# Six more drives of the selective scan on ScalarE and GpSimd, and the last pair's first result turned among the experts

### What does this kernel compute?

```python
def _L1_attn_ref(x, A_log, W_B, W_C, W_delta, b_delta, D_param):
    delta = softplus(einsum('bld,ed->ble', x, W_delta) + b_delta)
    Bt = einsum('bld,nd->bln', x, W_B)
    Ct = einsum('bld,nd->bln', x, W_C)
    dA = exp(delta[..., None] * -exp(A_log))
    x_db = (x * delta)[..., None] * Bt[:, :, None, :]     # the "drive"
    h = da * h + xdb                                      # scan over 735 steps
    y = einsum('bdn,bn->bd', h, c)
    return y + x * D_param

h = h + _L1_attn_ref(_layernorm(h), ...)
h = h + _L1_ffn_ref(_layernorm(h), ...)                   # 8 experts, top 2
```

### What does the change do?

In the first pair the drives of lanes 2, 7 and 14 go to ScalarE and GpSimd (before: none). In the last pair those of lanes 1, 3, 5, 8, 10, 11, 12 and 14 do (before: 1, 3, 5, 7 and 14). The result of the last pair's first row is no longer turned and added at lane 13, but after the experts' unit 2 on TensorE and unit 3 on VectorE; that of its second row moves from unit 2 to unit 3 on TensorE and unit 4 on VectorE. There the variance of the experts' next pair comes after the router's steps instead of before.

```diff
-POOL_LANES = [q * LANES + k for q in range(1, B // 2) for k in ((1, 3, 8) if q < B // 2 - 1 else (1, 3, 5, 7, 14))]
+POOL_LANES = [q * LANES + k for q in range(B // 2) for k in ((2, 7, 14) if q == 0 else (1, 3, 8) if q < B // 2 - 1 else (1, 3, 5, 8, 10, 11, 12, 14))]
...
-    turns.append((13, "y", 2 * q))
+    if q < B // 2 - 1:
+        turns.append((13, "y", 2 * q))
...
-                if n == 2:
-                    bank_turn("y", B - 1)
+                if n in (2, 3):
+                    bank_turn("y", B - 4 + n)
...
-                    if k == 13:
+                    if k == 13 and q < B // 2 - 1:
                         add_rows(2 * q)
...
                 dve.tensor_tensor(halves(gs[:, n % 2, :]), halves(gl[:, n % 2, :]), ps[:, 4:6, 0:HALF], ALU.mult).then_inc(gated_vec, 1)
-                if n == 2:
-                    add_rows(B - 1)
                 if q == 1 and k == 0:
                     route(q + 2, "sum")
-                if q < 2 and k == 2:
-                    route(q + 2, "var")
                 if q < B // 2 - 1:
                     for name in MOE_VEC_AT.get(k, []):
                         route(q + 1, name)
+                if n in (3, 4):
+                    add_rows(B - 5 + n)
+                if q < 2 and k == 2:
+                    route(q + 2, "var")
```

### What does the profiler show before the change?

How to read it: one execution, slowest core, us unless ns; L and a number is a source line. 1 busy time by engine, 2 the same in 40 slices (tenths; PEclk the granted TensorE clock), 3 DMA queues, 4 the chain that set the end, 5 groups by cost and what they waited for, 6 DMA issues and landing times.

```text
span 727.5 us, 11131 instructions
## 1 busy us (share of the span) xinstructions
PE 519.8 (71%) x3843; PEld 299.0 (41%) x3843; DVE 510.1 (70%) x762; ACT 294.7 (41%) x596; POOL 372.9 (51%) x306
## 2 busy tenths in 40 slices
PE   4996488683454039999986568577678757788986
PEld 2554377541121028888863212222223222244432
DVE  4234557777756328888986598799998889756553
ACT  1222332541231026666745354364364443345442
POOL 3013412225556620002777899887787796755230
PEclk9998698786776559999997597797796675599998
DMA  7221675000000083003213211001001000000001
GB/s 169 65 73 52 227 246 154 0 1 15 17 23 22 23 162 61 0 0 84 44 35 88 56 31 27 23 10 34 21 6 36 22 1 1 0 1 1 22 22 41
DMA packets 42967, 34.82 MB, mean 48 GB/s; under 512 B 29474, under 2 KB 37990, under 8 KB 42929
## 3 DMA queue, kind: packets, MB, share of 16 engines
q1 hardware_dynamic: 37904, 26.74, 14.3%
q0 software_dynamic: 5024, 7.59, 4.1%
HBM read 19.23 MB, written 11.07 MB: 42 GB/s over the span
## 4 chain that ended last, share of the span: by engine, by line
PE 42%; DVE 25%; POOL 14%; issue 12%; ACT 4%; DMA 2%; SPq 0%; DVEq 0%; POOLq 0%; ACTq 0%
PE ps L955 6%; PE ps L699 5%; PE ps L938 4%; POOL front L559 4%; DVE rear L2087 3%; POOL rear L659 3%; PE ps L1148 2%; PE ps L1088 2%; PE ps L1179 2%; PE ps L1097 2%; POOL sorted_dram L537 2%; DVE front L2087 2%; DVE rear L2047 2%; PE ps L868 2%; DVE front L2111 1%
## 5 line engine op out<-in xcount | busy, mean ns | idle before, releaser
L1097 PE MATMUL ps<-front,mid 96*128 96x512 bf16 (+1 forms) x256 | 74.4, 404 | 55.4 <-DVE rear L2047 36.7
L559 POOL DMA_INDIRECT front<-y_dram,sli x56 | 63.0, 1125 | 95.8 <-DMA y_dram<-front 80.6
L1902 DVE TENSOR_TENSOR mid<-ps,mid 128x768 f32<-128x768 f32 x80 | 72.6, 949 | 22.5 <-PE ps L938 22.4
L659 POOL TENSOR_TENSOR rear<-rear 128x736 f32<-128x736 f32 x43 | 77.8, 1815 | 17.9 <-PE ps L1088 11.5
L537 POOL DMA_INDIRECT sorted_dram<-rows,sli x56 | 55.7, 994 | 38.2 <-issue 15.8
L2087 DVE TENSOR_TENSOR_SCAN rear<-ps,rear 128x736 f32<-128x736 f32 x43 | 72.0, 1679 | 1.6 <-issue 1.1
L1515 ACT ACTIVATE ps<-ps,mid 128x736 f32<-128x736 f32 x64 | 54.3, 849 | 46.4 <-PE ps L1097 46.2
L1097 PEld LDWEIGHTS ps<-front,mid 96*128 96x128 bf16 x256 | 23.0, 111 | 107.6 <-issue 71.8
L955 PE MATMUL ps<-mid 128*64 128x128 f32 x960 | 60.8, 277 | 0.0
L2047 DVE TENSOR_TENSOR rear<-ps,rear 128x736 f32<-128x736 f32 x53 | 48.8, 921 | 11.9 <-PE ps L1097 8.8
L955 PEld LDWEIGHTS ps<-mid 128*64 128x64 f32 x960 | 53.1, 139 | 0.0
(11 more groups left out here) (316 smaller groups left out, 1133.2 us busy)
## 6 DMA issues: line engine op xcount, KB each, us to landing
rear<-in_tree SPq DMA_DIRECT2D x1, 6144.0 KB, 20.1
front<-rear SPq DMA_DIRECT2D x36, 92.0 KB, 2.1
sorted_dram<-rear POOLq DMA_DIRECT2D x1, 3280.0 KB, 14.1
front<-sorted_dram SPq DMA_DIRECT2D x3, 984.0 KB, 10.6
mid<-in_x SPq DMA_DIRECT2D x8, 187.5 KB, 4.1
mid<-in_x SPq DMA_DIRECT2D x8, 187.2 KB, 4.6
xi_dram<-xn SPq DMA_DIRECT2D x8, 183.8 KB, 2.1
front<-xi_dram SPq DMA_DIRECT2D x8, 183.8 KB, 3.0
```

The lines of the kernel that those rows point to most:

```text
L559: pool.indirect_dma_start(out=yg[:, i, :], out_offset=None, in_=y_dram[0:TILE * STORE_AT[i // SPAN + 1], :], in_offset=bass.IndirectOffset ...
L659: pool.tensor_tensor(hc[:, n % 4, :], hs_of(n), crep[:, n // 8 % 2, :], ALU.mult).then_inc(hc_pool, 1)
L1097: last = pe.matmul(wide_ps[:, base + lo:base + hi], sel, stk[q % 2][:, lane // 4, k * SW + lo:k * SW + hi], start=True, stop=True)
L1902: dve.tensor_tensor(zz[:, 2 * p + i, :].rearrange("p (c t) -> p c t", c=CH), ps[:, 2 * i:2 * i + 2, :].rearrange("p a c -> p (a c)")[:, 0: ...
```

### How long did it take before?

| | |
|---|---|
| median of 3 runs | 733.13 us (732.68 to 738.64) |
| profiled execution | 729.79 us, span 727.5 us |
| busy: PE / DVE / ACT / POOL | 519.8 / 510.1 / 294.7 / 372.9 us |
| first pair's lanes, first to last scan start | 411.56 to 465.53 us |
| last pair's lanes, first to last scan start | 571.16 to 632.59 us |
| experts, to the end | about 633 us to 727.5 us |

### What did the forecast say?

The prediction took GpSimd as the limit in the first pair and VectorE in the last. Its terms, +5.1 - 2.5 + 1 = +3.6 us, gave 736.5 us, with a range of 731.5 to 740.5 us.

### What happened to the run time?

Change in run time: +0.56%.

The changed kernel takes 738.76 us (median of 20 runs, 737.3 to 742.69) against 733.93 us before (20 runs, 731.27 to 738.9). The ratio is 1.0056, 95% interval 1.0034 to 1.0077: slower by half a per cent.

The account below looks back on a forecast made before the run.

Parts of the forecast that it names:

- first pair +5.1 us: First pair: three new products ahead of the second low part in GpSimd's order start the next pair about 5.1 us later.
- last pair -2.5 us: Last pair: about 4 us freed on VectorE, but three more GpSimd products; the experts start only about 2.5 us earlier.
- experts +1 us: Experts: one more TensorE turn, an add behind a gated product, a 1.88 us wait gone; put at 1 us lost.
- the way to the other side: Later stages' GpSimd idle 2.77 and 0.48 us covers most lag, the last pair's 4 us reach the end: about 730 us.
- 3.4 us of lag at the read-out of lane 8: First pair: the products for lanes 2 and 7 make GpSimd lag by about 3.4 us at what it calls the eighth read-out.
- 1.75 us for the third product: First pair: the third new GpSimd product adds 1.75 us to the lag ahead of the second low part.
- three drives fewer are worth 0.6 and 0.85 us on VectorE: Last pair: of three drives leaving VectorE, two are worth about 0.6 and 0.85 us, one falls away into a wait.
- The row's add out of the lanes, 2.69 us freed: Last pair: leaving the first row's add out from between the lanes frees 2.06 + 0.63 us on VectorE.

### Why was the prediction right, and where it was wrong?

The prediction was 736.5 us, 731.5 to 740.5, from three terms: first pair +5.1 us, last pair -2.5 us, experts +1 us. The measured 738.76 us, beside 733.93 us before (ratio 1.0056, 1.0034 to 1.0077), lies in the range. The main cause of the outcome was named: in the first pair GpSimd, not VectorE, sets the time, and three more products of about 1.75 us stand in its order ahead of the second low part, the last of the next pair's operands that GpSimd prepares, for which the next pair waits. With these three drives alone the kernel took 738.64 us beside 733.11 us before (ratio 1.0071, 1.0043 to 1.01). That is as much as the whole change costs.

That the total came so near is in part luck. With everything but the first pair's drives the kernel took 736.38 us beside 733.11 us (ratio 1.0024, 1.0001 to 1.0047), a loss of 1.8 us by the ratio and 3.3 us by the medians where the sum had a gain of 1.5 us. By the ratios the first pair's drives (5.2 us) and the rest (1.8 us) make 7 us; the whole change took 4.1 us more by the ratio, 4.8 by the medians. The two parts add up to more than the whole, by no more than the intervals allow, and the runs do not show whether they overlap or only scatter. (Small slips beside this: 733.13 + 3.6 is 736.7 us, and the terms of the way to the other side, 5.1 - 3.25 - 4 + 1, give 732 us and not 730.)

**First pair, +5.1 us: right.** The stretch from the first scan to the next pair's first drive went from 53.13 to 58.35 us, 5.22 more, in the changed kernel and in the one with these drives alone. The three products are 5.2 us too: the whole of them went through. The prediction split this into 3.4 us of lag at the read-out of lane 8 (it calls it the eighth; it is the ninth) and 1.75 us for the third product. The two parts were off and made up for each other: at that read-out the lag was 4.2 us (442.81 against 437.62 us, less 0.97 at the start), and 1.0 us came behind it, as a long fetch of 1.6 us stood behind that read-out before and stands in front of it after.

**GpSimd's later idle times as cover: rightly left as the other side.** The prediction's strongest way to the other side was that GpSimd's idle times at the start of the second pair would take up its lag. They were 2.77 and 0.48 us before, and 2.78 and 0.48 after. Such idle time is in front of work that itself waits for the low part, so it moves with it and holds no slack.

**Last pair, -2.5 us: wrong, sign included.** The experts were to start 2.5 us earlier; in the trace of the changed kernel their first gated product (VectorE's first product in the experts) comes 67.9 us after the scan of lane 0, against 64.6 before, so 3.4 us later. The step that failed is that three drives fewer are worth 0.6 and 0.85 us on VectorE. With the last pair's drives changed alone the kernel took 736.63 us beside 733.11 us (ratio 1.0024, 0.9997 to 1.0051), and the stretch from the scan of lane 0 to that of lane 13 took 54.98 us instead of 50.92. By the runs' time that is 1.8 us by the ratio and 3.5 us by the medians. Two things were left out of the sum:

- Beside GpSimd's products VectorE's operations with both operands in SBUF take longer. With lanes 10, 11 and 12 given to GpSimd and nothing else changed, the second scaling of the router's tokens took 3.67 us instead of 1.14, and three steps behind it 1.65, 1.69 and 1.39 us instead of 0.27, 0.27 and 1.63. A product of 0.92 us was bought off VectorE with one of 1.75 us on GpSimd that holds VectorE up elsewhere: the stretch grew by 1.94 us. The Trainium skill, page "SBUF — State Buffer", section "Who interferes with whom", says that a VectorE instruction with two SBUF inputs contends with a GpSimd instruction that reads SBUF, and that a reduction never does. The trace agrees with both: the operations named have two inputs in SBUF, and the TENSOR_REDUCE of 0.27 us between the held steps kept its 0.27.
- A lane's copy does more than save VectorE a product, it also frees x's one PSUM bank early. With lane 8 on GpSimd instead of lane 7, and nothing else changed, the kernel took 736.16 us beside 733.69 us (ratio 1.0046, 1.001 to 1.0082): TensorE waited 2.90 us for lane 7's drive, which stood behind the router's centring of 1.75 us, and the drive of lane 9 waited 2.36 us for TensorE. The stretch between the scans of lanes 5 and 9 grew by 2.07 us. The sum held nothing for it.

In the whole change less is lost than by the two alone: between the scans of lanes 5 and 9 it lost 1.23 us (14.73 us against 13.50), between those of lanes 9 and 12 it lost 1.07 us (16.02 against 14.95). That is 2.3 of the 4.1 us; the rest is under what stays open.

**The row's add out of the lanes, 2.69 us freed: the mechanism right, the size off.** The first row's result is no longer added between the last pair's lanes. With this move alone the kernel took 732.64 us beside 733.11 us (ratio 0.9984, 0.9963 to 1.0005). Of the 2.69 us VectorE kept 0.7; the rest went into the router's weights, which now stand beside GpSimd's products (1.72 and 1.77 us instead of 0.17 and 0.27, less a step before them that took 0.50 instead of 1.54).

**Experts, +1 us: about right in size, wrong in place.** The cost was expected where the two moved adds stand, among the first units. From the first gated product to the fifth the time hardly changed (12.97 us before, 12.65 after). With the move alone that stretch took 14.3 us in its one trace, where TensorE's granted clock stood at half until 3.4 us after the first gated product. Among the later ones, in all three traces with the moved turn, one interval between gated products is 3.71 or 3.72 us, where those without have 2.80: 0.92 us, at the third expert pair's weights. There a TENSOR_SCALAR of 0.17 us takes 1.08 beside a GpSimd scaling that is now late. From the fifth to the ninth product the five traces whose experts are unchanged differ among themselves by 2.3 us (10.6 to 12.9 us), so the 1.7 us between before and after there are not shown to be part of the change.

What stays open: the last pair's stretch is 4.1 us longer in every trace that has all its new drives, but 1.8 of the 4.1 us lie at the scans of lanes 4 and 5, ahead of any changed drive. There the granted clock of TensorE rose about 7 us later, 12.5 us after the scan of lane 0 instead of 5.3. Before:

```profile
571.16:577.16 6.00, 4.62 (x16) 1.15 (x14) 5.93 (x15) 2.72 (x5) 5.53 (x4) 0.56 0.00 0
577.16:583.16 6.00, 4.76 (x24) 1.82 (x24) 6.00 (x5) 4.38 (x8) 5.00 (x4) 1.00 0.00 0
```

After:

```profile
577.97:583.97 6.00, 4.62 (x16) 1.15 (x14) 5.93 (x15) 2.71 (x5) 5.52 (x4) 0.50 0.01 1
583.97:589.97 6.00, 5.95 (x18) 2.11 (x19) 6.00 (x5) 2.91 (x5) 4.96 (x4) 0.50 0.00 0
```

```profile
591.65 1.69 DVE L2088 TENSOR_TENSOR_SCAN rear<-ps,rear 128x736 f32<-128x736 f32 x1 [1.19 <-ACT ps L1516]
```

The third number from the end is the granted clock: 1.00 (2.4 GHz) in the second six microseconds before, 0.50 (1.2 GHz) after, with 4.62 us of TensorE's work ahead of it in both. At half clock the scan of lane 4 waited 1.19 us for its decay, the exponential that ScalarE takes. In the three traces with all the new drives the clock rose 12.3 to 12.5 us after the scan of lane 0. In the five others it rose 5.3, 5.2 and 9.4 us after that scan, and twice just before it, so the place moves between executions in which this part of the kernel is the same, and in none of them did these scans come late by more than 0.1 us. With one execution each, the late rise may be chance, and no run here tells.

### What carries over to other kernels?

Before work is given to an engine because its share of busy time is low, read its order where the work would go: GpSimd was busy for half of the span, but back to back in the first pair, where it also fetched rows, up to the operands that the next pair waits for, and every product put ahead of them came out at the end at full length. Price an offloaded operation by what it does to its new neighbours too: a product on GpSimd holds up VectorE's SBUF-to-SBUF steps beside it, so it belongs beside VectorE's scans and products out of PSUM, of which none in the four pairs' lanes took more than 1.70 and 0.93 us, before or after. And a copy that empties a PSUM bank is also a release; when it is moved, look at who waits for the bank.

### What did the runs show of the hardware that was not expected?

VectorE's operation with two SBUF inputs can stand beside as many GpSimd products as follow on each other, and not beside one only: the scaling that needs about 1 us took 6.01 us beside three products on end (593.77 to 598.90 us) and finished 0.94 us after the last. In the kernel before, at 607.10 us, such a scaling took 1.14 us though it began 0.2 us before one product ended and the next began, and it was GpSimd's next product that grew, to 2.57 us from 1.74. The traces do not show what decides which of the two goes first at such a seam. Some stretches between landmarks repeat within 0.1 us from execution to execution: 53.13, 53.15, 53.15, 53.13, 53.16 and 53.14 us in six executions of the unchanged first pair, and 13.50 us between the scans of lanes 5 and 9 in three of the unchanged last pair. A difference of 2 us in one of them is plain, where the runs' times, with a spread of up to 9.6 us, leave it in doubt. Others do not repeat so: from the second pair's first drive to the last pair's first scan, which no edit touched, the eight traces have 106.3 to 107.8 us.
